# The order of GpSimd's work ahead of the scan in a fused state-space and mixture-of-experts layer

### What does this kernel compute?

```python
def attn(x, A, Bm, C, D, W_in, b_in):                # on the normalised x
    u = einsum('bsh,nh->bsn', x, W_in) + b_in
    uB = einsum('bsn,mn->bsm', u, Bm)
    h_t = h_{t-1} @ A + uB_t                          # scan over the 256 steps, 32 states
    return einsum('bsn,hn->bsh', hs, C) + D

def ffn(x, gate_w, w1, b1, w2, b2):                  # on the normalised x: 8 experts, top 2
    gate_probs = softmax(xf @ gate_w.T)
    topk_scores, topk_idx = top_k(gate_probs, 2)
    topk_scores = topk_scores / sum(topk_scores)
    h = relu(einsum('td,ehd->teh', xf, w1) + b1)      # hidden width 512
    expert_out = einsum('teh,edh->ted', h, w2) + b2
    return einsum('ted,te->td', expert_out, combine)

x = x + attn(layernorm(x), ...)
x = x + ffn(layernorm(x), ...)
```

### Which lines change?

GpSimd's instructions ahead of the scan are put in another order; none is added or taken away. The zero row and its two transfers, the masks `ones`, `lower`, `restart` and the narrow tables `eiota`, `steps`, `biota` now come first. Then GpSimd waits until VectorE has normalised all eight tiles for the first layer (`s_norm_vector` at 8), makes `xd`, and then the wide tables `riota`, `uiota` and the four `number` parts, `spare` and `past`.

```diff
@@ -315,13 +315,6 @@
             nc.gpsimd.affine_select(out=ident[:], in_=ident[:], compare_op=ALU.not_equal, fill=1.0, base=0,
                                     pattern=[[-1, P]], channel_multiplier=1).then_inc(s_ident, 1)
 
-            pool.wait_ge(s_pack2_in, 16)
-            for i in range(TILES):
-                pool.wait_ge(s_x_in[i // 2], 16)
-                nc.gpsimd.tensor_tensor(xd[:, i, :, :], x_sb[:, i, :, :],
-                                        p2[:, PACK2["Dbc"]].unsqueeze(1).to_broadcast([P, J, D]),
-                                        ALU.add).then_inc(s_xd, 1)
-
             nc.gpsimd.memset(zrow[:], 0.0).then_inc(s_zero_row, 1)
             pool.wait_ge(s_zero_row, 1)
             for u in range(UB):
@@ -338,6 +331,19 @@
             count(eiota[:], [[0, COLS], [-1, E]], base=E)
             count(steps[:], [[0, E], [B, TOKENS // B]])
             count(biota[:], [[1, NB], [0, E]])
+            pool.wait_ge(s_const, 3)
+            nc.gpsimd.affine_select(out=lower[:], in_=lower[:], compare_op=ALU.is_gt, fill=0.0, base=0,
+                                    pattern=[[1, P]], channel_multiplier=-1).then_inc(s_const, 1)
+            nc.gpsimd.affine_select(out=restart[:], in_=restart[:], compare_op=ALU.not_equal, fill=0.0, base=0,
+                                    pattern=[[0, E], [1, COLS]], channel_multiplier=0).then_inc(s_const, 1)
+
+            pool.wait_ge(s_norm_vector, TILES)
+            pool.wait_ge(s_pack2_in, 16)
+            for i in range(TILES):
+                pool.wait_ge(s_x_in[i // 2], 16)
+                nc.gpsimd.tensor_tensor(xd[:, i, :, :], x_sb[:, i, :, :],
+                                        p2[:, PACK2["Dbc"]].unsqueeze(1).to_broadcast([P, J, D]),
+                                        ALU.add).then_inc(s_xd, 1)
             count(riota[:], [[1, P], [0, CH]])
             count(uiota[:], [[1, NU], [0, CH]])
             for h in range(HALVES):
@@ -345,12 +351,6 @@
                     count(dst[:, h * HT * J:(h + 1) * HT * J], [[J * P, HT], [1, J]], base=(1 if h else -HALF), q=J)
             count(spare[:], [[0, NB], [P, UB]], base=TOKENS - HALF, q=1)
             count(past[:], [[B, NB], [0, UB]])
-            pool.wait_ge(s_const, 3)
-            nc.gpsimd.affine_select(out=lower[:], in_=lower[:], compare_op=ALU.is_gt, fill=0.0, base=0,
-                                    pattern=[[1, P]], channel_multiplier=-1).then_inc(s_const, 1)
-            nc.gpsimd.affine_select(out=restart[:], in_=restart[:], compare_op=ALU.not_equal, fill=0.0, base=0,
-                                    pattern=[[0, E], [1, COLS]], channel_multiplier=0).then_inc(s_const, 1)
```

### What does the profiler show before the change?

How to read it: one execution, slowest core, us unless ns; L and a number is a source line. 1 busy time by engine, 2 the same in 40 slices (tenths; PEclk the granted TensorE clock), 3 DMA queues, 4 the chain that set the end, 5 groups by cost and what they waited for, 6 DMA issues and landing times.

```text
span 322.8 us, 4404 instructions
## 1 busy us (share of the span) xinstructions
PE 225.8 (70%) x1176; PEld 177.9 (55%) x1176; DVE 145.6 (45%) x445; ACT 144.7 (45%) x271; POOL 183.7 (57%) x204
## 2 busy tenths in 40 slices
PE   3127989492258999998787878778787877879000
PEld 2117974240147888886575756657575666657000
DVE  3999458987995233322313132222313132233075
ACT  2043611762033177775554646555464645555000
POOL 1992000303228757777777777777777777776200
PEclk9999999978555799999999999999999999999655
DMA  7930000350021211112111111211121111111298
GB/s 263 461 149 0 2 0 0 89 174 1 3 25 35 52 44 51 51 50 59 50 50 54 55 51 50 59 50 50 50 58 52 50 51 56 53 51 51 88 389 326
DMA packets 18428, 26.24 MB, mean 81 GB/s; under 512 B 7312, under 2 KB 11536, under 8 KB 18288
## 3 DMA queue, kind: packets, MB, share of 16 engines
q0 software_dynamic: 5056, 10.69, 11.9%
q1 hardware_dynamic: 11920, 12.74, 11.2%
q10 hardware_dynamic: 1440, 2.67, 2.3%
HBM read 16.51 MB, written 9.58 MB: 81 GB/s over the span
## 4 chain that ended last, share of the span: by engine, by line
POOL 42%; DVE 15%; issue 15%; PE 14%; DMA 8%; ACT 3%; ACTq 1%; DVEq 0%; POOLq 0%; SPq 0%
POOL y L407 21%; POOL xr L399 20%; DMA xhT<-y 3%; PE bank L947 3%; DVE xh L615 2%; PE bank L1085 2%; PE bank L940 2%; DMA x_sb<-x 2%; ACT xh L452 2%; DMA xr<-xg,idx 2%; DVE stats L584 2%; PE bank L1093 2%; DVE R L787 1%; PE bank L1063 1%; DMA y<-ys,target 1%
## 5 line engine op out<-in xcount | busy, mean ns | idle before, releaser
L524 ACT ACTIVATE hsb<-bank,wst 128x256 f32<-128x256 f32 x156 | 70.7, 474 | 79.6 <-PE bank L1085 79.6
L1085 PE MATMUL bank<-xgT,wst 128*128 128x256 f32 x312 | 84.7, 395 | 29.2 <-DVE xgT L833 29.2
L399 POOL DMA_INDIRECT xr<-xg,idx x78 | 79.0, 1013 | 30.6 <-issue 23.5
L407 POOL DMA_INDIRECT y<-ys,target x78 | 77.4, 993 | 28.1 <-issue 22.9
L1085 PEld LDWEIGHTS bank<-xgT,wst 128*128 128x128 f32 x312 | 54.5, 194 | 47.1 <-issue 39.1
L844 DVE TENSOR_SCALAR ys<-bank,xr 128x128 f32<-128x128 f32 x78 | 23.8, 346 | 120.2 <-DMA y<-ys,target 111.9
L1093 PE MATMUL bank<-hsb,wst 128*128 128x256 f32 x312 | 75.5, 386 | 0.0
L1093 PEld LDWEIGHTS bank<-hsb,wst 128*128 128x128 f32 x312 | 57.3, 193 | 6.5
L518 ACT ACTIVATE wst<-w_sb 128x1029 f32 x39 | 41.3, 1062 | 9.9 <-issue 8.7
L838 DVE TENSOR_SCALAR yT<-bank,wst 128x256 f32<-128x256 f32 x39 | 18.6, 476 | 13.2 <-PE bank L1093 13.2
L1063 PE MATMUL bank<-O,R 128*128 128x12 f16 (+1 forms) x128 | 13.8, 257 | 11.2 <-DVE O L779 8.8
(11 more groups left out here) (143 smaller groups left out, 199.6 us busy)
## 6 DMA issues: line engine op xcount, KB each, us to landing
w_sb<-wall SPq DMA_DIRECT2D x1, 4116.0 KB, 16.8
x_sb<-x SPq DMA_DIRECT2D x4, 512.0 KB, 6.8
xg<-xh SPq DMA_DIRECT2D x8, 256.0 KB, 2.7
xd<-y SPq DMA_DIRECT2D x8, 256.0 KB, 6.8
xhT<-y ACTq DMA_DIRECT2D x8, 256.0 KB, 7.2
out<-x_sb SPq DMA_DIRECT2D x8, 256.0 KB, 4.7
xr<-xg,idx POOLq DMA_INDIRECT x78, 2.6
y<-ys,target POOLq DMA_INDIRECT x78, 2.3
```

The lines of the kernel that those rows point to most:

```text
L399: nc.gpsimd.indirect_dma_start(out=xr[:, b % RING, u, :], out_offset=None, in_=xg, in_offset=bass.IndirectOffsetOnAxis(ap=idx[:, UB * b + ...
L407: nc.gpsimd.indirect_dma_start(out=y2, in_=ys[:, b % 2, u, :], in_offset=None, out_offset=bass.IndirectOffsetOnAxis(ap=target[:, UB * b + ...
L524: nc.scalar.activation(hsb[:, c, :], bank[c][:, 0:B], ACT.Relu, bias=wst[:, k % 2, WST - 1 - HC + c:WST - HC + c]).then_inc(s_hidden, 1)
L1085: mm(bank[c][:, 0:B], wst[:, k % 2, c * P:c * P + P], xgT[:, k % 2, :], start=True, stop=True).then_inc(s_hidden_product, 1)
```

### How long did it take before?

| | |
|---|---|
| time, median of 3 runs | 323.68 us (323.68 to 326.27) |
| the profiled execution's own time | 324.63 us |
| its span | 322.8 us |
| VectorE busy | 145.6 us (45%) |
| GpSimd busy | 183.7 us (57%) |
| TensorE busy | 225.8 us (70%) |
| chain that ended last, by engine | GpSimd 42%, VectorE 15%, issue 15%, TensorE 14%, DMA 8%, ScalarE 3% |

### Faster or slower?

Run time went down by 3.8%.

The changed kernel takes 312.06 us (median of 4 runs, 309.97 to 314.18) against 323.9 us: a ratio of 0.962 with a 95% interval of 0.954 to 0.970, or 11.8 us less (323.9 us is the median of four executions of the kernel before, one more than in its table). The forecast was 311.7 us in a range of 310.2 to 315.6.

A forecast was written before the change was run, and what follows sets the result against it. Up to the scan, VectorE's first normalisation was taken to bound the kernel. Savings of 5.8 us (variance) and 6.7 us (eight normalisations) made 12.5, less about half a microsecond, giving 311.7 us, range 310.2 to 315.6.

The forecast's parts named there:

- The two savings: First normalisation on VectorE: variance from 6.7 to about 0.9 us, eight normalisations from 8.8 to 2.1; together 12.5 us.
- Half a microsecond off for the closer first tiles and the later x: Before the scan: about half a microsecond deducted for less slack on TensorE and ScalarE and x landing later.
- The moved work is free: In the scan: xd (9.8 us) and wide tables (some 4.6) run from about 22 to 36 us, neither waited for.
- VectorE's scan steps take one operand from PSUM: In the scan: such an operation took its usual 0.67 us beside GpSimd's normalising, so steps should keep their length.
- The feared way out: In the scan: xd's additions hold some twelve VectorE steps about 1 us each, giving back the whole gain: 323.5 us.
- the 8.79 us: First eight normalisations on VectorE, read as stretched beside GpSimd; the twelve later ones take 3.16 us, 0.26 each.

### Why was the prediction right?

The main cause of the 11.8 us: in the kernel before, GpSimd's instructions held up VectorE's between the arrival of x and the scan, and VectorE was the chain there. Two holds, in which a VectorE instruction lasts far longer than its usual time and ends when GpSimd's does, make up nearly all of it. The additions of xd held the variance's six small steps (6.7 us, now 0.8), and a gapless series of constants held one single normalisation for 6.77 us (eight took 8.7 us, now 2.1). The scan's first step moved from 34.95 to 22.40 us.

**The two savings.** The prediction took 5.8 us off the variance and 6.7 us off the eight normalisations, by comparing each with the same instructions later in the trace, where GpSimd was idle. Measured by starts they are 5.9 and 6.7. It gave up to 1.19 us for a step of the variance; the longest were 1.30 us, which its sum, taken from the whole stretch, does not feel. With xd alone left in front, the kernel took 317.74 us: the normalisation's share (7.1 us of 324.8) came without the variance's.

**Half a microsecond off for the closer first tiles and the later x.** The later x was there, 0.5 us on the second quarter. The closer tiles cost nothing; the wait for TensorE ahead of the scan got 0.4 us shorter. So the scan began 12.55 us earlier and not 12.0, and the forecast of the time was met for a further reason, the clock below. That it came within 0.4 us is in part luck: the four executions spread over 4.2 us.

**The moved work is free.** xd ran from 22.3 to 32.1 us and the tables to 36.3, the first residual came at 37.4, and the scan kept its length (15.0 us from its first step to the first residual in both kernels). The prediction argued that VectorE's scan steps take one operand from PSUM and so are not held, from a residual that took 0.67 us beside GpSimd's normalising. The lengths bear it out: 0.28 us for such a step beside xd, as before without it. That the operand from PSUM is the reason was not tested by itself. The feared way out, every scan step held as the variance had been and all of the gain given back (323.5 us), did not happen.

**What the prediction read loosely.** It took the 8.79 us as eight stretched instructions. The trace of before has one instruction of 6.77 us among eight, held until a gapless series of 14 writes of constants was over. With nothing moved, but a wait between the constants, the kernel took 318.14 us (ratio 0.980), and the eight normalisations 2.3 us. With six more tables in one series written across the variance in the changed kernel, one VectorE step of 0.17 us lasted 6.84 us. But a gapless series does not always do this: with the new order and no wait for the normalisation, the wide tables followed each other just as closely beside the normalisations, and the longest of these was held for 1.49 us, until one table was over. What decides between the two stays open. The sum came out the same because only the total of the eight was in it.

**What it left out.** TensorE's clock. In the profiled execution of the changed kernel it falls to the lower level (0.50) within the first group of four of the second layer's transposes, where before it fell behind the fourth group; this costs 1.2 us by the first gather (83.12 against 94.47, 11.35 us earlier and not 12.55). At the start of the expert loop it is the kernel before whose clock falls once more, for about 3 us, and 0.8 us come back. The executions spread over 4.2 us, the slowest with the lowest mean clock (0.895) and the fastest with the highest (0.914), but the mean clock does not set the time: with the constants alone moved behind the normalisation, 317.73 us was measured at 0.903 and at 0.911. Why the clock falls earlier was not tested.

**Which part of the change does it.** Moving xd alone, behind the wait, gave 312.32 us, ratio 0.960 (0.955 to 0.965), the same as the whole change. The new order without the wait for the normalisation gave 320.14 us, ratio 0.985. So the wait in front of xd does most of the work, and sending the wide tables into the scan adds nothing that shows in the time; in the traces it brings the scan forward by 1.0 us, and TensorE's clock took that back.

The Trainium skill, "SBUF — State Buffer", section "Who interferes with whom", has the rule behind this: VectorE and GpSimd share one pair of ports, an exclusive lock, taken by a VectorE instruction in a two-port mode, which `tensor_scalar` can enter, or by one with two SBUF inputs against a GpSimd instruction that reads SBUF, but not against one that only writes. The runs agree on the kinds: with six written tables under way, three steps with two SBUF inputs took 0.18 us each and the single-input `mean` times a half, a `tensor_scalar`, was held; beside xd, which reads, the two-input steps were held as well, at 1.2 to 1.3 us. On the length they agree in part: the page says that the loser waits until the other's instruction is over. So it was beside xd and, in the new order without the wait, beside the wide tables (1.49 us at most), but in two traces it waited for a whole series, 6.8 us. The ports themselves show in no trace.

### What carries over to other kernels?

Look for VectorE instructions that last far longer than the same instruction elsewhere in the trace, by minimum and maximum and not by the mean, and see what GpSimd did meanwhile: work of GpSimd that is off the chain belongs where VectorE takes an operand from PSUM, or where VectorE waits anyway. A semaphore wait is enough to hold it back. Where it can't be moved, try waits between GpSimd's instructions, so that VectorE comes in between; that alone gave 6.7 us here. And look at the single instructions, not only at the time: an experiment can meet its expected time by another way than the one expected, as the new order without the wait did.

### What did the runs show of the hardware that was not expected?

- A VectorE TENSOR_SCALAR with one SBUF input was held for a whole gapless series of GpSimd writes: 6.77 us (a normalisation of usually 0.34 us) in the kernel before, 6.84 us (a 128x16 step of usually 0.17 us) behind six more tables. With waits between GpSimd's instructions the longest hold was about 1 us.
- Not every such series did this: with the wide tables right behind xd, as close to each other and without waits, each hold of a normalisation ended with one table, the longest after 1.49 us. What makes the difference is open.
- In the eight additions of xd, which stand behind a wait each, VectorE got one or two of the variance's steps through for each of them, at about 1.2 us. Whether the waits or the kind of the instruction let it in there was not tried.
- VectorE instructions with two SBUF inputs passed beside GpSimd instructions that only write SBUF at 0.18 us. The statistics (BATCH_NORM_STATS2, one SBUF input) passed at 0.28 us beside the writes of the six tables and beside the additions of xd alike.
- TensorE's granted clock fell at different points of the same work from kernel to kernel: behind the fourth group of the second layer's transposes before, within the first after the change (1.12 instead of 0.66 us for four), just ahead of the fourth with xd alone moved, and already within the scan with six more tables (16.9 instead of 15.0 us for the scan).
